# Cross-attention with a routed FFN on 8 cores: a new order of every engine's loop, head sums on VectorE, reciprocals on transposed blocks

### What does this kernel compute?

```python
# x: (8, 56, 256), context: (8, 1500, 256), 16 heads of 16, mask: (8, 1500)
xn = layernorm(x)
q, k, v = xn @ Wq.T + bq, context @ Wk.T + bk, context @ Wv.T + bv
scores = clip(q k^T / 4, -50, 50); scores = where(mask, scores, -50)
probs = softmax(scores); ctx = probs @ v
delta = clip(residual_scale, 0, 0.3) * (ctx @ Wo.T + bo)
x = x + (delta - mean) / sqrt(var + 1e-5) * gamma + beta
t = layernorm(x)
s = sigmoid(t @ gate_w); pick 4 of 8 groups, then 6 of 64 experts by s + bias
w = s[picked] / sum(s[picked]) * 2.5
y = sum over picked experts with room (48 places each) of w * (silu(t @ w_gate) * (t @ w_up)) @ w_down
y = y + (silu(t @ ws_gate) * (t @ ws_up)) @ ws_down
x = x + y
```

### What was edited?

- The sum over the head moves from ScalarE (an activation with an accumulator) to VectorE (a reduction), two of 1,124 columns a window; in windows 1 to 6 one in each of the first two chunks.
- The reciprocal of the softmax's sums is taken on 32x32 transposes: 7 values per partition in place of 224. VectorE reads the product from PSUM twice in place of copying it out, and TensorE's next product into that bank waits until the division is done.
- Side work is ordered anew in all engines: second half of the values and keys' first half in chunk 0, keys' second half in chunk 1, first half of the next window's values in chunk 2. ScalarE's loop follows TensorE's order. The second half of a tile's routing moves to the next window.
- The opening turns and projects the own queries ahead of the keys; the query weights come over ScalarE's DMA queue, and head 0 and tail 1 are loaded earlier.
- Seven weight slots in place of five, and five early jobs in place of three: five half jobs stand in windows 4 to 6, five in window 7.
- Probabilities have two buffers in place of three. The residual scale goes into gamma and into the variance, which takes away one operation a tile.
- The general pass for other masks, which does not run on this data, is cut of its split-precision path.

```diff
-EARLY = 3
+EARLY, FIRST = 5, 3
 PIECE = 2 * 2 * KH * JW
-SLOTS = 5
+SLOTS = 7
...
-JOB_BANKS = ((4, 5), (4, 5), (4, 5), (0, 1), (2, 3), (4, 5), (0, 1), (2, 3))
-EARLY_TURN_BANKS = (4, 5, 6)
+JOB_BANKS = ((7, 7), (7, 7), (7, 4), (4, 5), (4, 5), (0, 1), (2, 3), (0, 1))
+TURN_BANKS = (6, 4, 5, 6, 4, 5, 2, 0)
...
+        p_sb = sb("p_sb", [128, 2, PW])
+        den_T = sb("den_T", [128, NG4 * S // 32, 32])
+        rden_T = sb("rden_T", [128, NG4 * S // 32])
         rden = sb("rden", [128, NG4 * S])
-        ctxT = sb("ctxT", [128, NG4, TOK])
-        bvx = sb("bvx", [128, NG4, TT])
-
+        ctxT = sb("ctxT", [128, NG4, 2 * TT])
...
-                q.wait_ge(s.gu_psum, p - SLOTS + 2)
+                q.wait_ge(s.gu_psum, 2 * (p - SLOTS) + 3)
             elif p == SLOTS - 1:
                 after(q, s.summed, free)
             q.dma_start(slot(p), wgu_in[p] if p < JOBS else wd_in[p - JOBS]).then_inc(s.piece_in[p % SLOTS], 16)
...
             load_tail(0)
-            sp.dma_start(wqT[:], wq_in).then_inc(wq_in_, 16)
             sp.dma_start(wv_raw[:], wv_in).then_inc(wv_in_, 16)
+            load_head(0)
+            load_tail(1)
             sp.dma_start(x_sb[:, 1:NT], x_in[:, 1:NT]).then_inc(x_rest_in, 16)
-            load_tail(1)
-            load_head(0)
             load_head(1)
             load_tail(2)
...
+            act.dma_start(wqT[:], wq_in).then_inc(wq_in_, 16)
...
-                def sum_head(w):
-                    act.wait_ge(s.head_in[w % HEADS], 16 * (w // HEADS + 1))
-                    act.wait_ge(s.tail_in[w % TAILS], 16 * (w // TAILS + 1))
-                    for k in range(KH):
-                        nc.scalar.activation(ctx_head[:, w % HEADS, k], ctx_head[:, w % HEADS, k], ACT.Copy,
-                                             accum_out=ctx_tail[:, w % TAILS, k, TAIL:TAIL + 1]).then_inc(s.summed, 1)
...
+                silu_early(slice(0, FIRST))
+                nc.scalar.activation(sh_gu[:, 0], sh_gu[:, 0], ACT.Silu).then_inc(s.silu_ready, 1)
+                silu_early(slice(FIRST, EARLY))
+                silu_late(5)
+                for j in range(FIRST):
                     hidden_turned(j)
-                silu_late(5)
+                silu_late(6)
                 nc.scalar.activation(warm[:], ident[0:1, 0:1], ACT.Exp)
                 tokens_turned(NT - 1)
                 hidden_turned(3)
                 hidden_turned(4)
                 exp_logits(NT - 1)
                 nc.scalar.activation(warm[:], ident[0:1, 0:1], ACT.Silu)
-                silu_late(6)
                 silu_late(7)
...
+                def sum_head(w, k):
+                    dve.wait_ge(s.head_in[w % HEADS], 16 * (w // HEADS + 1))
+                    dve.wait_ge(s.tail_in[w % TAILS], 16 * (w // TAILS + 1))
+                    nc.vector.tensor_reduce(ctx_tail[:, w % TAILS, k, TAIL:TAIL + 1], ctx_head[:, w % HEADS, k], AX.X, ALU.add).then_inc(s.summed, 1)
...
                 def attention_output(b):
                     dve.wait_ge(s.pv_done, CH * per * (b + 1))
-                    nc.vector.tensor_copy(o_raw[:], PS[:, O_BANK, 0:NG4 * S]).then_inc(s.out_saved, 1)
-                    dve.wait_ge(s.out_saved, b + 1)
-                    step(nc.vector.stream_shuffle(den[:], o_raw[:], [16 + i % 16 for i in range(32)]))
-                    step(nc.vector.reciprocal(rden[:], den[:]))
-                    nc.vector.tensor_tensor(ctxT[:, :, b * S:(b + 1) * S], o_raw[:].rearrange("p (g s) -> p g s", g=NG4),
+                    o = PS[:, O_BANK, 0:NG4 * S]
+                    step(nc.vector.transpose(den_T[:].rearrange("p b x -> p (b x)"), o))
+                    step(nc.vector.reciprocal(rden_T[:], den_T[:, :, HD]))
+                    step(nc.vector.transpose(rden[:].rearrange("p (b x) -> p b x", x=32),
+                                             rden_T[:].unsqueeze(2).to_broadcast([128, NG4 * S // 32, 32])))
+                    nc.vector.tensor_tensor(ctxT[:, :, b % 4 * S:(b % 4 + 1) * S], o.rearrange("p (g s) -> p g s", g=NG4),
                                             rden[:].rearrange("p (g s) -> p g s", g=NG4), ALU.mult).then_inc(s.ctx_ready, 1)
...
                     clean(delta[:], raw[:], t_a[:], t_m[:], None)
-                    step(nc.vector.tensor_scalar(delta[:], delta[:], rs_bc[:, 0:1], None, ALU.mult))
 
                 def token_moments(t):
-                    moments([delta[:]], t)
+                    moments([delta[:]], t, rs_sq[:, 0:1])
                     step(nc.vector.scalar_tensor_tensor(out=raw[:], in0=delta[:], scalar=mv[:, t, 0:1], in1=gamma_bc,
...
+                def hidden_early(jobs):
+                    nc.vector.tensor_tensor(h[:, jobs], h[:, jobs], up_raw[:, jobs], ALU.mult).then_inc(s.h_ready, 1)
+
+                def hidden_shared():
                     nc.vector.tensor_tensor(sh_gu[:, 0], sh_gu[:, 0], sh_gu[:, 1], ALU.mult).then_inc(s.sh_ready, 1)
-                    nc.vector.tensor_tensor(h[:, 0:EARLY], g_raw[:, :, 0], g_raw[:, :, 1], ALU.mult).then_inc(s.h_ready, 1)
 
                 def hidden_late(j):
-                    dve.wait_ge(s.silu_ready, j)
...
+                    step(normalised([xn[:, 0]], [x_sb[:, 0]], 0, 1))
+                    clean_normalised(0, 1)
                     dve.wait_ge(mask_done, 16)
                     step(nc.vector.tensor_scalar(attend[:], mask_i[:], 0.5, None, ALU.is_gt))
                     nc.vector.tensor_scalar(sc_scale[:], attend[:], 1.0 / HD ** 0.5, None, ALU.mult)
                     nc.vector.tensor_scalar(sc_bias[:], attend[:], 50.0, -50.0, ALU.mult, ALU.add).then_inc(mask_ready, 1)
-                    step(normalised([xn[:, 0]], [x_sb[:, 0]], 0, 1))
-                    clean_normalised(0, 1)
-                    nc.vector.tensor_reduce(any_head[:], attend[0:KC, B * CH:].rearrange("p (b c) -> p b c", b=B)[:, :, 0:(GWIN - 1) * CH],
-                                            AX.XY, ALU.max).then_inc(any_ready, 1)
-                    dve.wait_ge(x_rest_in, 16)
-                    moments([x_sb[:, i] for i in range(1, NT)], 1)
                     dve.wait_ge(early_done, 16)
                     queries_saved(slice(0, KH), slice(0, TT), PS[:, O_BANK, 0:KH * TT].rearrange("p (j t) -> p j t", j=KH), 1)
                     dve.wait_ge(q_clean, 1)
                     for hh in range(2):
                         nc.vector.tensor_scalar(q_bd[:, 0:2, :, hh], qT[:, :, 0:TT].rearrange("p j (b s) -> p b j s", s=S),
                                                 head_mask[:, hh:hh + 1], None, ALU.mult).then_inc(qbd_ready, 1)
-                    normalised([xn[:, i] for i in range(1, NT)], [x_sb[:, i] for i in range(1, NT)], 1, 2).then_inc(s.dve_step, 1)
-                    done[0] += 1
-                    dve.wait_ge(s.dve_step, done[0])
-                    clean_normalised(1, NT)
-                else:
-                    for w in range(2):
-                        context_lo(w)
+                    dve.wait_ge(x_rest_in, 16)
+                    moments([x_sb[:, i] for i in range(1, NT)], 1)
 
                 def side(w, c):
                     u, t = divmod(w, per)
                     first = t == 0
-                    if not general and w == 0 and c == 2:
-                        queries_saved(slice(0, 1), slice(TT, TOK), PS[:, M_BANK, 0:REST].unsqueeze(1), 2)
-                    if not general and w == 1 and c == 0:
-                        queries_saved(slice(1, 2), slice(TT, TOK), PS[:, M_BANK, 0:REST].unsqueeze(1), 3)
-                    if not general and w == 1 and c == 1:
+                    if not general and w == 0 and c < 2:
+                        sum_head(0 if c == 0 else 1, 0)
+                        sum_head(0 if c == 0 else 1, 1)
+                    if not general and 0 < w < B - 1 and c < 2:
+                        sum_head(w + 1, c)
+                    if not general and w == 0 and c == 0:
+                        step(normalised([xn[:, i] for i in range(1, NT)], [x_sb[:, i] for i in range(1, NT)], 1, 2))
+                        clean_normalised(1, NT)
+                    if not general and w == 0 and c == 1:
+                        nc.vector.tensor_reduce(any_head[:], attend[0:KC, B * CH:].rearrange("p (b c) -> p b c", b=B)[:, :, 0:(GWIN - 1) * CH],
+                                                AX.XY, ALU.max).then_inc(any_ready, 1)
+                    if not general and w == 1 and c < 2:
+                        queries_saved(slice(c, c + 1), slice(TT, TOK), PS[:, M_BANK, 0:REST].unsqueeze(1), 2 + c)
+                    if not general and w == 1 and c == 2:
                         dve.wait_ge(flag_psum, 1)
                         step(nc.vector.tensor_scalar(flag_f[:], PS[0:1, M_BANK, 0:1], 0.0, None, ALU.is_gt))
                         nc.vector.tensor_copy(flag_i[:], flag_f[:]).then_inc(flag_ready, 1)
                         dve.wait_ge(pack_done, 16)
                         step(nc.vector.tensor_scalar(rs_bc, rs_bc, 0.0, 0.3, ALU.max, ALU.min))
```

(222 more changed lines are left out.)

230 lines of the change are left out of this document (91 added, 139 removed).

### What did one profiled run look like?

One profiled execution on the slowest core, in us unless ns is written; L12 is line 12 of the kernel. 1 busy time (PEld: TensorE's weight loads), 2 busy tenths in 40 slices (PEclk: granted clock), 3 DMA queues, 4 the chain that ended last, 5 costly groups with the idle time before them and its releaser, 6 DMA issues.

```text
span 183.9 us, 4057 instructions; the slowest of 8 cores (178.6 to 183.9 us)
## 1 busy us (share of the span) xinstructions
PE 144.5 (79%) x1676; PEld 94.2 (51%) x1676; DVE 95.6 (52%) x291; ACT 82.1 (45%) x135; POOL 10.0 (5%) x22
## 2 busy tenths in 40 slices
PE   0097593979849999896699996993989996968990
PEld 0055452745626677573578683761444443436760
DVE  1327511049640719878419778197365892377101
ACT  3015628733970566776326774252244336441000
POOL 3301000000000002100002100012000020000000
PEclk9999669699985999999579999999699999996999
DMA  5999999808949950999400035000079999994000
GB/s 47 295 322 328 339 322 326 286 21 220 292 171 213 267 203 13 258 302 245 198 4 0 4 128 219 0 4 0 0 273 339 300 315 320 330 358 172 0 4 21
DMA packets 7293, 34.30 MB, mean 186 GB/s; under 512 B 846, under 2 KB 3062, under 8 KB 5606
## 3 DMA queue, kind: packets, MB, share of 16 engines
q1 hardware_dynamic: 6982, 33.93, 58.8%
q10 hardware_dynamic: 288, 0.07, 0.2%
HBM read 33.93 MB, written 0.06 MB: 185 GB/s over the span
## 4 chain that ended last, share of the span: by engine, by line
PE 46%; DVE 27%; ACT 11%; issue 6%; DMA 4%; POOL 3%; SPq 0%; DVEq 0%; ACTq 0%
PE PS L951 10%; PE PS L1104 6%; PE PS L881 5%; PE PS L922 5%; ACT p_sb L418 5%; ACT room_h L385 5%; DVE rden L641 4%; PE PS L861 4%; DMA ctx_tail<-in_ctx 4%; PE PS L913 4%; PE PS L896 3%; DVE p_sb L634 3%; POOL rstd L308 3%; PE PS L1028 2%; PE PS L997 2%
## 5 line engine op out<-in xcount | busy, mean ns | idle before, releaser
L418 ACT ACTIVATE p_sb<-PS,sc_bias,sc_scale 125x896 f32<-125x896 f32 (+1 forms) x24 | 26.4, 1098 | 31.7 <-PE PS L896 31.7
L634 DVE TENSOR_SCALAR p_sb<-p_sb 125x896 f32<-125x896 f32 (+1 forms) x24 | 15.0, 625 | 41.9 <-ACT p_sb L418 41.7
L861 PE MATMUL PS<-ctx_tail,wk_raw 128*128 128x376 f32 x64 | 24.9, 534 | 9.4 <-DMA ctx_tail<-in_ctx 9.4
L881 PE MATMUL PS<-wv_raw,ctx_tail 128*125 128x256 f32 (+1 forms) x96 | 27.1, 423 | 0.0
L951 PE MATMUL PS<-w_slots,ownT 128*64 128x384 f32 x112 | 21.3, 525 | 2.5 <-ACT room_v L468 2.0
L896 PE MATMUL PS<-q_bd,room_k 32*125 32x112 f32 (+1 forms) x384 | 18.2, 307 | 4.9 <-ACT p_sb L418 2.1
L861 PEld LDWEIGHTS PS<-ctx_tail,wk_raw 128*128 128x128 f32 x64 | 12.8, 212 | 16.6 <-issue 10.8
L881 PEld LDWEIGHTS PS<-wv_raw,ctx_tail 128*125 128x125 f32 (+1 forms) x96 | 17.8, 199 | 3.9 <-issue 0.4
L385 ACT ACTIVATE room_h<-room_h 128x1124 f32<-128x1124 f32 x16 | 18.1, 1136 | 0.5 <-DMA room_h<-in_ctx 0.5
L896 PEld LDWEIGHTS PS<-q_bd,room_k 32*125 32x125 f32 (+1 forms) x384 | 13.9, 198 | 7.4 <-issue 3.3
L913 PEld LDWEIGHTS PS<-p_sb,room_v 125*32 125x32 f32 (+1 forms) x768 | 11.5, 114 | 9.0 <-issue 7.9
(11 more groups left out here) (136 smaller groups left out, 145.5 us busy)
## 6 DMA issues: line engine op xcount, KB each, us to landing
w_slots<-in_wgu SPq DMA_DIRECT2D x7, 1536.0 KB, 10.1
room_h<-in_ctx SPq DMA_DIRECT2D x8, 1124.0 KB, 11.8
w_slots<-in_wd SPq DMA_DIRECT2D x3, 1536.0 KB, 11.3
ctx_tail<-in_ctx SPq DMA_DIRECT2D x8, 376.0 KB, 6.5
room_h<-in_wgu SPq DMA_DIRECT2D x1, 1536.0 KB, 8.8
room_h<-in_wd SPq DMA_DIRECT2D x1, 1536.0 KB, 11.5
pack<-in_pack SPq DMA_DIRECT2D x1, 1424.5 KB, 16.9
x_sb<-in_x SPq DMA_DIRECT2D x1, 336.0 KB, 9.0
```

The lines of the kernel that those rows point to most:

```text
L418: nc.scalar.activation(p_sb[0:r, n % 3].rearrange("p (g x) -> p g x", g=NG4), PS[0:r, S_BANK:S_BANK + GR, 0:KH * PAIR], ACT.Exp, bias=sc_b ...
L634: nc.vector.tensor_scalar(p, p, EXP_MIN, EXP_MAX, ALU.max, ALU.min).then_inc(s.p_ready, 1)
L861: ins = mm(PS[:, K_BANK[j], 0:TAIL], weights, c, start=(i == 0), stop=(i == len(terms) - 1))
L881: ins = mm(dst, x, weights, start=(i == 0), stop=(i == len(terms) - 1))
```

### How long did it take before?

| | |
|---|---|
| time, median of 3 runs | 185.28 us (185.23 to 187.14) |
| profiled execution | 185.81 us, span of its slowest core 183.9 us (cores 178.6 to 183.9 us) |
| busy share of the span | TensorE 79%, VectorE 52%, ScalarE 45%, GpSimd 5% |
| ScalarE's sums over the head (L385) | 16 of 1,136 ns, 18.1 us |
| chain that ended last | TensorE 46%, VectorE 27%, ScalarE 11%, issue 6%, DMA 4% |
| idle time of TensorE's projection of keys before its first transfer | 9.4 us |
| moved by DMA | 34.30 MB, mean 186 GB/s |
| granted TensorE clock | 0.914 in the slowest core (0.914 to 0.941) |

### What did the forecast say?

The prediction took the order in which TensorE, ScalarE and VectorE hand each other work as the bound, TensorE closest to full. Gains of 9 + 2 + 2.5 us were to turn 185.3 into 172 us, range 164 to 179.

### Did it help?

The edit cost 3.1% of the run time.

| | before | after |
|---|---|---|
| time, median | 186.2 us (185.2 to 195.3, 4 runs) | 192.0 us (190.4 to 192.4, 4 runs) |
| ratio to before, 95% interval | | 1.031 (1.017 to 1.044) |
| span of the slowest core, profiled | 183.9 us | 190.6 us |
| granted TensorE clock, that core | 0.914 | 0.893 |
| end of the last product of window 0 / 7 | 42.6 / 140.8 us | 33.5 / 149.6 us |

The kernel became 3% slower. In some executions, whatever the kernel, the cores of one die show a lower clock and the time is longer (195.3 us of before is one); ratios leave slow runs out, and for two of the kernels further down only the two fastest runs are left, so they have a time but no ratio.

A forecast was written before the change was run, and what follows sets the result against it.

The forecast's parts named there:

- The opening: Window 0, with sums on VectorE and head 0 loaded earlier: ends at about 33 us instead of 42.06, 9 us sooner.
- The attention output: Wide reciprocal and shuffle become three small operations on VectorE: estimated 1.7 us less per window, directly on TensorE's wait.
- The price of a sum: VectorE gains two sums over the head per window, about 1.2 to 1.3 us each.
- Windows 1 to 7: From 98 us, net gain about 2 after 5.6 us more jobs; without jobs a window falls from 12.8 to about 11.5.
- The tail: From 140.85 us to the end, 43 us: shorter attention output and one less wait behind a job gain 2 to 3 us.
- The way to the other side: Sums delay VectorE's clips and token steps TensorE awaits; 16 exposed at 1.3 us give 188 us; slower by over 1%: 0.06.

### Why was the prediction wrong?

The forecast was 172 us (164 to 179), and 90% for faster; measured were 192.0 us. The main cause of the slower outcome is where the change put VectorE's sums over the head: in front of the query and token steps that TensorE waits for, with a lower TensorE clock behind most of the longer waits. With the sums alone moved behind those steps, still on VectorE, the kernel took 177.3 us; with them back on ScalarE 176.0 us (0.942 of before).

Step by step:

- **The opening, forecast 9 us shorter because the sums leave ScalarE and their data come earlier: right in size, but not through the sums.** Window 0's last product ends at 33.5 us in place of 42.6; forecast was 33. With the sums back on ScalarE, at the ends of the same chunks, it still ends at 35.1, and in the kernel before with only the sums moved to VectorE at 43.9. So most of the gain comes from the new order and its earlier loads, at most 1.6 us from the sums' engine, and that the number was met is in part luck. About 2.5 us of this is work that the new order moved into window 1 (a part of the values, 1.1 us, and of the queries, 1.4 us).
- **The attention output, forecast 1.7 us less per window: right in kind, too large, and not a wait at every window.** VectorE spends 1.42 us in place of 2.74 on it, 1.3 us less. The forecast put the gain directly on a wait at each window's end; the trace of before has only two such waits in windows 1 to 7, 3.2 and 2.0 us, and these 5.2 us are gone.
- **The price of a sum, forecast 1.2 to 1.3 us: right.** It is 1.316 us. The Trainium skill says in "VectorE: DVE Perf Modes", section "Rules for kernel authors", that `tensor_reduce` is VectorE's slowest operation, and to consider restructuring it on a hot path. The trace agrees against the clip, where 896 columns take 625 ns and the sum's 1,124 take 1,316; it does not against the reciprocal, where 224 columns took 1,553.
- **Windows 1 to 7, forecast 98 us less 2: this is the step that failed.** They took 116.1 us (from 33.5 to 149.6). The forecast took VectorE's mean load (it stays below TensorE) as the measure of what the sums cost, and concluded that windows without jobs would fall from 12.8 to 11.5 us. (Seven times 1.3 us less 5.6 for more jobs is 3.5, not the 2 that it put into its sum.) Less the jobs of about 2.8 us each, five now and three before, a window took (116.1 - 14) / 7 = 14.6 us. VectorE was busy for 55% of the span, yet TensorE waited for it 16.4 us in these windows against 10.4 before. In a strict order it matters what stands in front of a step, not how full the engine is: into window 3 VectorE ran the attention output, a clip and a 1.3 us sum for the next window before the 0.4 us normalisation that TensorE stood still for.
- **The clock was not in the sum at all.** Behind the waits of 3.88 and 2.35 us TensorE's granted clock was 0.50 and 0.59 for the next 3.7 and 8.4 us; products took 0.98 us there in place of 0.60. Filling the waits with products that nobody reads brought 192.0 down to 183.2 us and the clock of the slowest core from 0.893 to 0.953, with the waits themselves kept. How the loss divides shows in the kernel with the sums last: its profiled span is 14.6 us shorter, of which TensorE is busy 8.0 us less (142.9 in place of 150.9) with the same products, at the higher clock, and 6.6 us are time in which it did not work. The part of the clock is not all due to the sums: 3.3 of the 8.0 us lie behind window 7, where no sum stands. The Trainium skill describes this in "TensorE: Matmul & The Clock Gate", section "HAM oscillation — how this bites in real kernels": an engine that waits between bursts of products starts the next at half rate. The traces agree behind the waits of 3.88 and 2.35 us, but not behind every wait: in the kernel before, eight products took 3.75 us behind a wait of 3.22 us and 1.99 us, full speed, behind one of 2.00.
- **The tail, forecast 2 to 3 us shorter: right.** From the last product to the end it is 41.0 us in place of 43.1, although the down projection ran at a clock of 0.86 in place of 0.96 and took 12.1 us in place of 10.7.
- **The way to the other side was named**, sums that delay steps TensorE waits for in strict order, 188 us; but it was given 6%, and priced without the clock. (Sixteen sums at 1.3 us are 21 us, which on top of 172 is 193 and not 188. That this is near the measured 192.0 is chance: the sums were not exposed in full, TensorE's waits for VectorE in windows 1 to 7 grew by 6.0 us, and the clock added to that.) The real terms are -9.1 us in the opening, +17.9 in windows 1 to 7 (5.6 for two more jobs, 2.5 for the work moved there, 9.8 slower) and -2.1 in the tail, +6.7 us in all.

What the rest of the change is worth is seen with the sums on ScalarE: 5.8% faster than before, about 10 us. That kernel (176.0 us) came near the forecast of 172. The new order of the tokens, in which the second normalisation and the routing come later, costs nothing that shows by itself, but makes the sums dearer: put back, it saves 6 us while the sums stand in front (186.0 us), and nothing that shows once they stand last (176.3 against 177.3 us). With it put back, moving the sums last is worth 9.7 us; with it kept, 14.7. The sums moved alone to VectorE in the kernel before cost it about 11 us.

Left open: which of the twelve places of the sums costs most, as they were not tried one by one, and how the opening's gain divides between the new order and the earlier loads. The kernel with the sums last still has two stretches of at least 4.7 us at a clock of 0.50, behind idle times of 1.9 and 2.6 us that end with no wait that the profile shows, while the clock stayed at 1.00 behind its 1.6 us wait for the tokens in window 3. What they cost was not tried.

### What carries over to other kernels?

Before work is moved to an engine with room, walk its program once and ask of every step behind the new place whether another engine waits for it; put filler work whose result is needed late behind such steps, never in front. Twelve of the same 16 operations, put elsewhere on the same engine, were worth 15 us by that alone. And price a new wait of TensorE at more than its length where the trace shows the lower clock behind such waits; here it followed waits of 2.35 and 3.88 us and not one of 2.00.

### What did the runs show of the hardware?

Superfluous work made a kernel faster: 30 extra products (TensorE's busy time is 154.5 in place of 150.9 us) took 8.8 us off the time, as the granted clock stayed at 1.00 in stretches where it had been 0.50 to 0.59. A transpose of 32x32 blocks on VectorE costs the same from PSUM (416 ns for 224 columns) as from a broadcast of 7 values per partition (411 ns), about what the shuffle cost (404 ns); the gain came from the reciprocal alone, 1553 ns for 224 columns and about 0.20 us for 7.
